# Three stage beginnings reordered and the WKV loop laid out anew in a six-stage transformer kernel

## What was changed

Attention: the all-reduce on GpSimd is moved behind the first row's key parts, VectorE makes the first row's query rest before the root, and the second row's splits go behind the masks and their transfers, on VectorE and ScalarE. rwkv: the loop is unrolled, works on one batch row at a time, leaves the products in PSUM, has its weights spread once by GpSimd, and sums heads with a 128x128 matrix that accumulates channel-major in four banks; the bonus goes the same way; the final normalisation is a pipeline over the four chunks, with the mean subtracted by a matmul. Experts: the router's matmuls go between the transposes, the gates' exponential stands behind the first step's gelus, the loops on ScalarE and VectorE are unrolled, and in the first of the two stages VectorE makes the cosine's argument between its additions. State space: the sine is the first thing on ScalarE, and the rows of B are sent out and used for one batch row at a time. Below is the diff, cut; left out are declarations, the old forms of shortened expressions and the change of banks 4 and 5 to 6 and 7 for the projections.

```diff
--- before.py
+++ after.py
@@ -105,14 +105,17 @@
...
+    def pe_chunk(t_, k):
+        if k >= 2:
+            t_.wait_ge(xn_ready, k - 1)
+        for j in range(4):
+            t_.wait_ge(xn_tm_ready, 4 * k + j + 1)
+            last = nc.tensor.transpose(banks[k % 2][:, j * P:(j + 1) * P], xn_tm[:, 4 * k + j, :], ident[:])
+        last.then_inc(transposed, 1)
+
...
@@ -352,11 +356,11 @@
         for b in range(B):
             g.wait_ge(high_k, b + 1)
             nc.gpsimd.tensor_tensor(kf[:, b, :], kf[:, b, :], kpart[0][:, b, :], ALU.subtract).then_inc(rest_k, 1)
-            if b == 1:
+            g.wait_ge(mid_k, b + 1)
+            nc.gpsimd.tensor_tensor(kpart[2][:, b, :], kf[:, b, :], kpart[1][:, b, :], ALU.subtract).then_inc(low_k, 1)
+            if b == 0:
                 g.wait_ge(mm_ready, 1)
                 nc.gpsimd.partition_all_reduce(mm2a[:], mm2[:], P, env.rmax).then_inc(mm_all, 1)
-            g.wait_ge(mid_k, b + 1)
-            nc.gpsimd.tensor_tensor(kpart[2][:, b, :], kf[:, b, :], kpart[1][:, b, :], ALU.subtract).then_inc(low_k, 1)
...
@@ -383,6 +387,10 @@
...
+        def high_of_q(b):
+            a.wait_ge(padded, b + 2)
+            nc.scalar.activation(qpart[0][:, b, :], qf[:, b, :], ACT.Copy).then_inc(high_q, 1)
...
@@ -400,15 +408,13 @@
             if half and is_k:
                 a.wait_ge(proj_out, j + 1)
                 nc.scalar.activation(kpart[0][:, b, :], kf[:, b, :], ACT.Copy).then_inc(high_k, 1)
-                a.wait_ge(padded, b + 2)
-                nc.scalar.activation(qpart[0][:, b, :], qf[:, b, :], ACT.Copy).then_inc(high_q, 1)
                 if b == 0:
                     a.wait_ge(n2_ready, 1)
                     nc.scalar.activation(root[:], n2[:], ACT.Sqrt).then_inc(rn_ready, 1)
+                if b == 0:
+                    high_of_q(0)
+                    split_k(0)
                     split_q(0)
-                    split_k(0)
-        split_q(1)
-        split_k(1)
         a.wait_ge(masks_t, 1)
...
         mask_rows(a, 0, 0)
         mask_rows(a, 1, 1)
+        split_k(1)
+        high_of_q(1)
+        split_q(1)
...
@@ -498,6 +507,7 @@
             nc.vector.tensor_tensor(qpart[2][:, b, :], qf[:, b, :], qpart[1][:, b, :], ALU.subtract).then_inc(low_q, 1)
 
         pad(0)
+        rest_of(0)
         v.wait_ge(rn_ready, 1)
...
@@ -509,8 +519,6 @@
         for b in range(B):
             ch(nc.vector.memset(ext[0:REG, :, b * TPB:b * TPB + 1], -3e38))
         nc.vector.reduce_max(mm2[:], ext[:], AX_X).then_inc(mm_ready, 1)
-        rest_of(0)
-        pad(1)
         low_of(0)
         v.wait_ge(mm_all, 1)
...
         nc.vector.tensor_scalar(masks[:, 2, :], masks[:, 2, :], -BIG, None, ALU.mult).then_inc(masks_ready, 1)
+        pad(1)
         rest_of(1)
         low_of(1)
...
@@ -865,22 +880,42 @@
 
     def pool(g):
         nc.gpsimd.memset(w2[:], 0.0).then_inc(w2_zero, 1)
...
+        nc.gpsimd.memset(same_head[:], 1.0).then_inc(hs_step, 1)
+        nc.gpsimd.memset(to_lane[:], 0.0).then_inc(hs_step, 1)
...
+        nc.gpsimd.tensor_copy(wv_rep[:].rearrange("c j (h k) -> c j h k", k=D),
+                              w["W_v"][:].rearrange("c (h j) -> c j h", j=D).unsqueeze(3).broadcast_to([P, D, H, D]))\
+            .then_inc(hs_ready, 1)
...
+        for b in range(B):
+            nc.gpsimd.tensor_tensor(rk[:, b, :], r_cm[:, b, :], k_cm[:, b, :], ALU.mult).then_inc(rk_ready, 1)
+        g.wait_ge(g_half, 1)
+        nc.gpsimd.tensor_tensor(mixed[0][:], mixed[0][:], xn[:], ALU.add).then_inc(mix_ready, 1)
+
+        for j in range(D):
+            for b in range(B):
+                if j >= 2:
+                    g.wait_ge(y_mm, B * (j - 2) + b + 1)
+                g.wait_ge(st_ready, B * j + b + 1)
+                nc.gpsimd.tensor_tensor(read[j % 2][:, b, :], state[j % 2][:, b, 0:T], r_cm[:, b, :], ALU.mult)\
...
+            if j == 2:
+                for c in range(NCH):
+                    g.wait_ge(bonus_out, c + 1)
+                    nc.gpsimd.tensor_tensor(part(bonus, c), part(bonus, c), part(v_cm, c), ALU.mult).then_inc(bonus_ready, 1)
...
+        for dst in (k_cm, r_cm, v_cm):
...
+        def turned(c):
             a.wait_ge(yn_t, c + 1)
-            nc.scalar.activation(flat(y)[:, c * BANK:(c + 1) * BANK], bank[c], ACT.Identity,
-                                 scale=cols[:, 7:8], bias=cols[:, 8:9]).then_inc(yn_cm, 1)
+            nc.scalar.activation(part(y, c), bank[c], ACT.Identity, scale=cols[:, 7:8], bias=cols[:, 8:9]).then_inc(yn_cm, 1)
+
+        def square(c):
+            a.wait_ge(yc_mm, c + 1)
+            nc.scalar.activation(part(sq, c), bank[4 + c], ACT.Square).then_inc(sq_ready, 1)
+
+        def root(c):
+            a.wait_ge(var_ready, c + 1)
+            nc.scalar.activation(stat[:, 3, c * HPC:(c + 1) * HPC], stat[:, 1, c * HPC:(c + 1) * HPC], ACT.Sqrt).then_inc(root_ready, 1)
+
+        for t in range(NCH + 2):
+            for lag, stage in ((2, turned), (1, root), (0, square)):
+                if 0 <= t - lag < NCH:
+                    stage(t - lag)
...
+            if m == "g":
+                v.sem_inc(g_half, 1)
+            else:
+                nc.vector.tensor_tensor(dst[:], dst[:], xn[:], ALU.add).then_inc(mix_ready, 1)
...
+        v.wait_ge(proj_out, 2 * NCH)
+        for j in range(D):
+            for b in range(B):
+                values = ps[:, 4 + 2 * b:6 + 2 * b, :].rearrange("p k n -> p (k n)")
+                v.wait_ge(v_mm, B * j + b + 1)
+                nc.vector.tensor_tensor(values, values, k_cm[:, b, :], ALU.mult).then_inc(kv_ready, 1)
+                v.wait_ge(kv_ready, B * j + b + 1)
+                if j >= 2:
+                    v.wait_ge(read_ready, B * (j - 2) + b + 1)
+                nc.vector.tensor_tensor_scan(state[j % 2][:, b, 1:T + 1], wd_cm[:, b, :], values, 0.0, ALU.mult, ALU.add)\
+                    .then_inc(st_ready, 1)
+
+        def total(c):
+            v.wait_ge(bonus_ready, c + 1)
+            v.wait_ge(y_mm, B * (D - 1) + c // 2 + 1)
+            nc.vector.tensor_tensor(part(y, c), bank[c], part(bonus, c), ALU.add).then_inc(y_sum, 1)
+
+        def variance(c):
+            cols_c = slice(c * HPC, (c + 1) * HPC)
+            v.wait_ge(sq_ready, c + 1)
+            nc.vector.reduce_sum(stat[:, 0, cols_c], per_head(part(sq, c)), AX_X).then_inc(var_step, 1)
+            v.wait_ge(var_step, c + 1)
+            nc.vector.tensor_scalar(stat[:, 1, cols_c], stat[:, 0, cols_c], 1.0 / D, GN_EPS, ALU.mult, ALU.add).then_inc(var_ready, 1)
+
+        def normal(c):
+            v.wait_ge(root_ready, c + 1)
+            at = lambda k: stat[:, k, c * HPC:(c + 1) * HPC]
+            inverse_root(nc, ch, at(2), at(3), at(1), at(0))
+            nc.vector.tensor_tensor(per_head(part(yn, c)), per_head(bank[4 + c]),
+                                    stat[:, 2, c * HPC:(c + 1) * HPC].unsqueeze(2).broadcast_to([P, HPC, D]), ALU.mult)\
+                .then_inc(yn_ready, 1)
+
+        def gate(c):
             v.wait_ge(yn_cm, c + 1)
-            nc.vector.tensor_tensor(flat(yg)[:, sl], flat(y)[:, sl], flat(g_cm)[:, sl], ALU.mult).then_inc(gated, 1)
-        for t in range(NT):
-            v.wait_ge(out_mm, t + 1)
-            nc.vector.tensor_tensor(x[:, t, :], bank[4 + t % 4][:, 0:C], x[:, t, :], ALU.add).then_inc(x_done, 1)
-
-
-    ORDER = ("w", "k", "r", "g", "v")
-
-    NEEDED = [0, 0, NCH, 3 * NCH, 0]
-    PROJ = {"w": "td_w1", "k": "W_k", "r": "W_r", "g": "W_g"}
+            v.wait_ge(proj_out, 5 * NCH)
+            nc.vector.tensor_tensor(part(yg, c), part(y, c), part(g_cm, c), ALU.mult).then_inc(gated, 1)
+
+        def add(c):
+            v.wait_ge(out_mm, c + 1)
+            nc.vector.tensor_tensor(x[:, 4 * c:4 * c + 4, :], bank[4 + c].rearrange("p (t c) -> p t c", c=C), x[:, 4 * c:4 * c + 4, :],
+                                    ALU.add).then_inc(x_done, 1)
+
+        for t in range(NCH + 4):
+            for lag, stage in ((4, add), (3, gate), (2, normal), (1, variance), (0, total)):
+                if 0 <= t - lag < NCH:
+                    stage(t - lag)
...
+    ORDER = ("w", "k", "r", "v", "g")
...
+        def values(j, b):
+
+            if j:
+                t_.wait_ge(st_ready, B * (j - 1) + b + 1)
+            for c in (2 * b, 2 * b + 1):
+                last = nc.tensor.matmul(bank[4 + c], wv_rep[:, j, :], part(xv, c), start=True, stop=True)
+            last.then_inc(v_mm, 1)
+
+        def readings(j, b):
+
+            t_.wait_ge(read_ready, B * j + b + 1)
+            if j == 0:
+                t_.wait_ge(bonus_out, 2 * b + 2)
+            for c in (2 * b, 2 * b + 1):
+                last = nc.tensor.matmul(bank[c], to_lane[:, j, :], part(read[j % 2], c), start=(j == 0), stop=(j == D - 1))
+            last.then_inc(y_mm, 1)
...
+            if m == "v":
+                t_.wait_ge(hs_ready, D + 2)
+                values(0, 0)
+        t_.wait_ge(proj_out, 5 * NCH)
+        values(0, 1)
+        t_.wait_ge(scale_u, 1)
```

(175 more changed lines are left out.)

227 lines of the change are left out of this document (69 added, 158 removed).

## The computation

```python
x = x + 0.5 * gated_attention(ln(x))     # 16 heads of 8
x = x + rwkv6(ln(x))                     # token mixing with a recurrence
x = x + 0.5 * gated_attention(ln(x))     # the same weights
x = x + 0.5 * experts(ln(x))             # 8 experts, top 2, gelu, 128 -> 512 -> 128
x = x + state_space(ln(x))               # 512 channels, 16 states
x = x + 0.5 * experts(ln(x))
```

```python
# gated_attention: a token is "positive" when its mean cosine to g_info, scaled to 0..1, is over 0.9;
# positive tokens attend to positive keys and the 5 registers, the others to the rest and the registers
sim = (qg_n * q_n).sum(-1).mean(-1); sim = (sim - sim.min()) / (sim.max() - sim.min()); pos = sim > 0.9
# rwkv6, per token t, head h, with S of 8 x 8:
kv = k_t[:, :, :, None] * v_t[:, :, None, :]
y = einsum('bhk,bhkj->bhj', r_t, S + u * kv);  S = S * wd_t[:, :, :, None] + kv
# then y is normalised per head, times gamma, plus beta, times silu(g), @ W_o
# experts: all 8 are computed, out += expert_i(x) * gate_i
# state_space
hd_enc = hd * cos(pos[:, None] * floquet_phases[None, :])
Bseq = hd_enc @ b_proj;  Cseq = hd_enc @ c_proj
h = decay * h + dt * x_t * B_t;  y_t = einsum('bdn,bn->bd', h, C_t)
out = (y + hd @ skip_proj) @ output_proj
```

## The kernel as it stood

| what | value |
|---|---|
| median of 3 runs | 2097.97 us (2094.54 to 2099.62) |
| the profiled execution | 2098.79 us, span 2097.1 us |
| TensorE busy | 1785.3 us (85%) |
| VectorE busy | 1339.2 us (64%) |
| ScalarE busy | 921.6 us (44%) |
| GpSimd busy | 402.8 us (19%) |
| mean granted TensorE clock | 0.898 |

### One profiled run, no edit

One profiled execution on the slowest core, in us unless ns is written; L12 is line 12 of the kernel. 1 busy time (PEld: TensorE's weight loads), 2 busy tenths in 40 slices (PEclk: granted clock), 3 DMA queues, 4 the chain that ended last, 5 costly groups with the idle time before them and its releaser, 6 DMA issues.

```text
span 2097.1 us, 34056 instructions
## 1 busy us (share of the span) xinstructions
PE 1785.3 (85%) x11839; PEld 986.9 (47%) x11839; DVE 1339.2 (64%) x2433; ACT 921.6 (44%) x1571; POOL 402.8 (19%) x210
## 2 busy tenths in 40 slices
PE   3699899996976429998999799997779999979998
PEld 2122222233444301222222467775268888857776
DVE  4698889934565849998996321115589999831112
ACT  4047777783300312777777534342212222234443
POOL 3100000000033120000000000000099999700000
PEclk8579999998976756999999889998899999979999
DMA  5200101000000022110010000000021111000000
GB/s 168 100 23 34 43 34 41 25 12 13 0 0 0 4 91 80 40 37 34 34 43 12 31 11 20 10 20 0 3 101 61 60 43 61 1 21 20 20 20 20
DMA packets 45789, 72.93 MB, mean 35 GB/s; under 512 B 6958, under 2 KB 21320, under 8 KB 45640
## 3 DMA queue, kind: packets, MB, share of 16 engines
q1 hardware_dynamic: 44760, 70.44, 10.1%
q10 hardware_dynamic: 880, 0.56, 0.1%
HBM read 46.29 MB, written 16.26 MB: 30 GB/s over the span
## 4 chain that ended last, share of the span: by engine, by line
PE 44%; DVE 29%; POOL 11%; issue 9%; ACT 3%; DMA 2%; DVEq 0%; ACTq 0%; POOLq 0%; PEldq 0%
DVE attn_mx L546 19%; PE ps L1302 11%; POOL ssm_inj L1430 11%; PE ps L1294 11%; PE ps L688 5%; PE ps L661 4%; PE ps L1090 2%; PE ps L676 2%; ACT attn_prob L434 1%; DVE ssm_hst L1515 1%; PE ps L114 1%; DVE rwkv_state L980 1%; PE ps L1035 1%; DMA attn_KX<-attn_MR 1%; PE ps L716 1%
## 5 line engine op out<-in xcount | busy, mean ns | idle before, releaser
L546 DVE TENSOR_REDUCE attn_mx<-ps 128x1 f32<-128x512 f32 x1056 | 639.4, 683 | 73.8 <-PE ps L661 73.8
L434 ACT ACTIVATE attn_prob<-ps 128x686 f32<-128x686 f32 x768 | 527.0, 742 | 252.2 <-PE ps L676 251.9
L661 PE MATMUL ps<-attn_KX,attn_QX 64*128 64x512 bf16 x1024 | 372.8, 425 | 53.3 <-DMA attn_KX<-attn_MR 36.4
L1430 POOL TENSOR_TENSOR ssm_inj<-ssm_X,ssm_Br 128x1024 f32<-128x1024 f32 x128 | 300.4, 2387 | 67.5 <-DMA ssm_Br<-ssm_BD 67.5
L1264 DVE SCALAR_TENSOR_TENSOR x<-ps,moe_gate_e,x 128x128 f32<-128x128 f32 x256 | 72.1, 344 | 374.6 <-PE ps L1302 374.6
L1515 DVE TENSOR_TENSOR_SCAN ssm_hst<-ps,ssm_inj 128x1024 f32<-128x1024 f32 x128 | 293.2, 2291 | 22.3 <-POOL ssm_inj L1430 15.1
L688 PE MATMUL ps<-attn_prob,attn_VX 128*32 128x343 f32 x3072 | 305.6, 470 | 1.0 <-ACT attn_prob L434 1.0
L676 PE MATMUL ps<-attn_QX,attn_KX 64*128 64x343 bf16 x1536 | 263.2, 317 | 19.7 <-ACT attn_prob L434 11.2
L1209 ACT ACTIVATE moe_hid<-ps,moe_b 128x512 f32<-128x512 f32 x256 | 175.9, 687 | 235.9 <-PE ps L1294 235.9
L661 PEld LDWEIGHTS ps<-attn_KX,attn_QX 64*128 64x128 bf16 x1024 | 93.9, 94 | 384.3 <-DVE attn_mx L546 326.5
L1591 PEld LDWEIGHTS ps<-ssm_w_z,ssm_hst 128*128 128x128 f32 x2048 | 237.4, 193 | 60.7 <-DVE ssm_hst L1515 33.2
(11 more groups left out here) (296 smaller groups left out, 1183.6 us busy)
## 6 DMA issues: line engine op xcount, KB each, us to landing
ssm_Br<-ssm_BD SPq DMA_DIRECT2D x32, 512.0 KB, 4.7
attn_A<-attn_ast SPq DMA_DIRECT2D x16, 514.5 KB, 3.8
moe_W<-L_ffn_w SPq DMA_DIRECT2D x32, 256.0 KB, 3.0
attn_QX<-attn_QS SPq DMA_DIRECT2D x32, 255.8 KB
attn_KX<-attn_KS SPq DMA_DIRECT2D x32, 248.0 KB
attn_QS<-attn_qp SPq DMA_DIRECT2D x24, 264.0 KB, 4.0
attn_KS<-attn_kp SPq DMA_DIRECT2D x24, 256.0 KB, 3.5
x<-L_attn_x SPq DMA_DIRECT2D x4, 256.0 KB, 5.0
```

The costliest lines, as they stand in the source:

```text
L434: nc.scalar.activation(prob[n % PR][:, :, :], ps[:, 2 * (n % 2):2 * (n % 2) + 2, 0:QC], ACT.Exp)\
L546: nc.vector.reduce_max(mx[:, half, col:col + 1], score[k % 3], AX_X).then_inc(score_free, 1)
L661: last = nc.tensor.matmul(score[k % 3], QX[slot][side(head), head, tile * P:(tile + 1) * P], KX[slot][side(head), head // 2, half * BANK:( ...
L1430: nc.gpsimd.tensor_tensor(inj[i % DT][:], X[:, d, cols], Br[n % RB][:, cols], ALU.mult).then_inc(inj_ready, 1)
```

## A guess before measuring

Stages do not overlap, so gains were summed, with the WKV loop bound by a closed ring: rwkv 54, attention 16, experts 7 and state space 23 make 100 us, giving 1998 us, range 1978 to 2025.

## On the chip

Run time went down by 4.3%.

The changed kernel takes 2004.61 us (median of 4 runs, 2002.49 to 2007.22); the kernel before took 2096.26 us beside it. The ratio is 0.957, with a 95% interval of 0.9558 to 0.9582: faster by 4.3%, 92 us. The forecast was 1998 us, in a range from 1978 to 2025.

What follows compares the result with a forecast made beforehand.

Steps and rivals of the forecast that it cites:

- four terms: Whole kernel: gains of 54 us in rwkv, 16 in attention, 7 in experts and 23 in state space, 100 us together.
- attention: Both attentions: all-reduce and mask row leave the chain, 7 to 10 us less what loads hold back, twice: 16 us.
- the rwkv stage: Whole rwkv stage: sums ending near 629 instead of 676 give 47 us, its pipelined end 7 more: 54 us.
- The loop: WKV loop in rwkv: with rows split and products in PSUM, 16 half steps of 3.7 us, about 60 us.
- closed ring: WKV loop before the change: said to bind the loop, 101 us for 8 lanes, two scans taking 4.5 us.
- this delay: Second row's start in rwkv: delayed by one more projection and an addition now on GpSimd; no separate size given.
- the beginning: rwkv before its WKV loop: the loop begins a few us earlier because the bonus chain leaves the path.
- The tail: rwkv from the last sums to the next stage: becomes a pipeline over chunks of about 27 us, 7 us gained.
- The state-space stage: Its beginning: no wait for the cosine and one row's B enough, first injection near 1495 instead of 1523.5: 23 us.
- the price that was named: State-space stage: the second row's B then comes some 5 us late, counted within the 23 us gain.
- The argument made between the experts' additions: Experts' stage: angle work of up to 4.4 us beside 1.1 us of additions fits into a 7.0 us step.
- The experts: Both experts' stages: first matmul's 4.0 us exponential wait goes, two table loads take some back: 3.5 us, twice: 7.

## Looking back

### Why the prediction was right in the sum and where it missed

The forecast was 1998 us, 100 us less than before, and the measured time was 2004.6 us, 92 us less. The direction, the main cause and the range held. Of the four terms one, attention, was at least twice what it turned out to be, and the largest, the rwkv stage, came out right in the sum partly by luck.

**The main cause is the rwkv stage.** With the old rwkv stage put back alone the kernel took 2059.2 us, 54.6 us more; the forecast gave it 54. The two traces put 14.4 us of it ahead of the loop, 35.6 us into the loop up to the first use of its sums, and 5.2 us into the tail. Ahead of the loop one projection was added; a bonus chain of VectorE and 32 small matmuls (16 for the bonus, 16 for the values in token order) went. No run separates these.

**The loop.** The forecast: the old loop is a closed ring in which VectorE, TensorE and GpSimd take turns, and with rows split one row's values and readings run under the other row's scan, so 16 steps of 3.7 us, about 60 us, with the loop starting some 6 us earlier. Where nothing holds it up, a step takes 3.45 us, 1.21 for the product and 2.29 for the scan less a small overlap. With one wait widened, so that the next lane's values need both rows' scans, the kernel took 2025.3 us, 20.7 us more: so much hangs on this overlap, some 5 us of it through waits that were longer at a lower clock (0.90 over that loop). So the mechanism was right, but the parts were not. From its start to the first use of the sums the loop takes 65.5 us, 5.5 more than forecast, since waits stand in it that had no price. One is of 4.0 us for the second row's first values, behind the gate's projection, which waits for GpSimd's addition; the forecast had named this delay. One of 1.6 us follows it. One is of 3.15 us in the middle, where GpSimd makes four bonus products of 4.95 us together and the readings queue behind them. The faster step gives back 4 us of these 8.8. What made up for the rest was the beginning, 14.4 us shorter instead of some 6. Beginning and loop gave 50.0 us together, against 47 forecast: two errors of opposite sign.

**The clock, which the forecast left out.** In the old loop the granted TensorE clock was 0.74 on average, in the new one 1.00 (1.00 is the upper of its two levels, 2.4 GHz, and 0.50 the lower, 1.2 GHz). These are the matmuls that make the values, of the first, second and fourth lane before and of one row after:

```profile
575.26 3.70 PE L1090 MATMUL ps<-rwkv_xv,rwkv_wv_rep 128*128 128x512 f32 x8 [1.16 <-DVE rwkv_wv_rep L970]
...
584.54 5.96 PE L1090 MATMUL ps<-rwkv_xv,rwkv_wv_rep 128*128 128x512 f32 x8 [5.58 <-DVE rwkv_wv_rep L970]
...
606.98 6.69 PE L1090 MATMUL ps<-rwkv_xv,rwkv_wv_rep 128*128 128x512 f32 x8 [2.10 <-DVE rwkv_wv_rep L970]
```

```profile
586.36 1.88 PE L1096 MATMUL ps<-rwkv_xv,rwkv_wv_rep 128*128 128x512 f32 x4
```

Before, eight of them took 3.7 us in the first lane and 5.2 to 6.7 us in the other seven, each time after TensorE had stood idle for 1.4 to 5.6 us. The first lane took 9.2 us and the others 11.5 us on average, though VectorE was busy for 7.3 to 7.5 us in every one. An estimate from these numbers: at the first lane's pace the old loop would have been 7 x 2.2 = 15.6 us shorter. So much of the 35.6 us may be the clock. TensorE was busy for 77.3 of the old loop's 101.1 us and is busy for 59.6 of the new one's 65.5. No run holds the clock fixed, so this share is not shown.

**The tail** was forecast 7 us shorter and is 5.2 us shorter: VectorE is idle 4.2 us at its start while the first chunk goes over TensorE and ScalarE for its squares.

**The state-space stage** was forecast 23 us shorter and is 25.8 shorter in the trace. Putting the cosine's argument back into the stage alone cost 13.9 us, making the stage wait for both rows at its start alone 10.0 us. The first injection comes 28.1 us earlier after the stage's start, and the price that was named, the second row's B coming some 5 us late, is in the trace as 4.6 us: 23.5 us. The other 2.3 us are within the scatter of this stage, which lasts 361.6 to 364.1 us in the traces of five kernels that leave it alone. The argument made between the experts' additions was free: TensorE sets the step of 7.0 us there, VectorE's 4.4 us beside 1.1 us fit in, and the experts' stage took 251.6 us with the passes and 251.5 without.

**The experts** were forecast 3.5 us shorter each and are 2.5 and 2.3. The first matmul starts 4.7 us earlier after the stage's start (20.4 to 15.7 us), but the first 16 take 9.96 instead of 9.40 us, and the next group waits 1.2 us for the gates, because the exponential that they need now stands behind four gelus and a table load. I had counted the table loads and not the gates' own wait.

**The step that failed is attention.** The forecast: the all-reduce and the mask row leave the second row's work behind them, 7 to 10 us at the first scores, less what the loads of queries and keys hold back. I took next to nothing off for the loads, and so came to 8 us an attention. The chain did become 13.0 us shorter up to the mask row. But the scores need the first load as well. It begins only 4.9 us earlier (43.5 against 48.4 us), and 24.9 us pass from there to the first scores, so they start only 4.7 us earlier (68.4 against 73.1 us). With the old order put back the kernel took 2011.3 us: both attentions together gave 6.6 us, or 8.0 by the lengths of the stages in the traces, and not 16. With each transfer of 62 rows cut into one of 48 and one of 14 rows the kernel took 1995.0 us, 9.6 us less than the changed one, and the first scores started at 60.1 us: the load was what held them. The chain of waits named the masks' transfer into KX in both kernels. It took 8.5 us before, 8.1 us with the transfers cut and 16.2 us in the changed kernel. Load and masks count up one semaphore, so the 16.2 us should have been read as waiting for the load and not as the masks' latency. In the kernel before, 24.7 us passed from the load's start to the scores, as many as after, and the masks took no longer than with the transfers cut. So both seem to have ended there at about the same time; which of them was last no run shows.

What makes the load slow is in the stretches of the traces: 50 GB/s at a DMA share of 0.13, about two of 16 engines. The Trainium skill, page "DMA: Bandwidth & Descriptors", section "Why a DMA increments its semaphore by 16 and not by 1", says that the number of engines is the largest one up to 16 that divides the slowest dimension of both sides. By that rule it is 2 for 62 rows, 16 for 48 and 14 for 14. The trace agrees: 0.13 of 16 engines is 2.1, and with 48 and 14 rows the share is 1.02 to 1.08.

### What to carry to other kernels

When two conditions release the same wait, a chain shows only one name; before a shortening is counted, look up when the other one ended. Measure it from its own start: an interval that stays the same while the named condition moves by 13 us (here 24.7 and 24.9 us) points at a bound, and a run that shortens it alone can show it. A ring over three engines with two independent halves of data is worth splitting; look at the TensorE clock of the ring as well, since its waits were longer where the clock was lower (2.1 us at 1.00, 3.7 at 0.54). A VectorE pass that fits under the step of a stage bound by TensorE was free here.

### What the runs showed of the hardware that was not expected

Transfers of 62 rows moved at 50 GB/s at a DMA share of 0.13; the same bytes as 48 and 14 rows moved at 176 to 200 GB/s at a share of 1.02 to 1.08. So eight times the share gave about four times the rate. From 56 us on the rate was 329 GB/s, but the stores of the second row's queries, issued at 56.4 us, are in it.

GpSimd's all-reduce over partitions started 5.7 us after GpSimd had become free, in both orders, though its input had been there for 14.3 us in the old order and for 2.4 us in the new one. In the kernel after, the next GpSimd product began 6.8 us behind it. So such an operation took some 13 us of GpSimd's time around 0.37 us of work.

VectorE's subtraction of 1056 columns with both operands in SBUF took 1.26 us before and 4.33 us after, where it now runs beside GpSimd's addition of 2048 columns, which took 5.51 instead of 4.48 us:

```profile
56.86 1.26 DVE L498 TENSOR_TENSOR attn_qp<-attn_qf,attn_qp 128x1056 bf16<-128x1056 f32 x1 [1.15 <-ACT attn_qp L392]
```

```profile
57.72 5.51 POOL L366 TENSOR_TENSOR attn_xb<-x,half_bproj 128x2048 f32<-128x2048 f32 x1
...
60.02 4.33 DVE L507 TENSOR_TENSOR attn_qp<-attn_qf,attn_qp 128x1056 bf16<-128x1056 f32 x1 [1.15 <-ACT attn_qp L400]
```

The subtraction began 3.2 us before GpSimd's addition ended and took 3.1 us longer, as if it had waited for it. It took the same 4.33 us with the transfers cut, at a DMA share of about 1, and 1.26 us in the old order beside a load at 0.13, so the DMA is not the cause. The scans and products of the new loop read one operand from PSUM and kept 2.29 and 1.21 us beside GpSimd's products, which kept 2.35 us. The Trainium skill, page "GPSIMD Engine Reference", section "1. Specifications", says that GpSimd shares its SBUF interfaces with VectorE and contends with instructions of two SBUF inputs. Here the trace agrees, 1.26 against 4.33 us.
